# A smaller opening block, and two normalisations over spans of superblocks

## The edit

The opening block keeps the constants (moved to functions, otherwise the same), four loads of tokens on two queues, and the first values of the first norm's seven semaphores. All other loads are issued in the first norm's block, by the sync engine and ScalarE, and the other first values are given there too, by TensorE (47) and by the sync engine (59). Both norms do the small operations, the root and the reciprocal over spans of 1, 3 and 4 superblocks, with four buffers for the normalised tiles instead of two. The weights' low parts move from GpSimd to the vector engine. Of K and V only the last block of 128 keys of each chunk is cleared.

```diff
+def x_parts(i):
+    return 0 if i == 0 else 1 if i < SB_TILES else i // 2
+X_PARTS = [sum(x_parts(i) == n for i in range(NSB)) for n in range(NSB // 2)]
+def load_tokens(eng, s, i):
+    r = slice(i * SB_TILES, (i + 1) * SB_TILES)
+    eng.dma_start(s.x[:, r, :], s.sources["tokens"][:, r, :]).then_inc(s.s_x[x_parts(i)], 16)
+def load_on_sp(sp, s):
+    of = s.sources
+    for i in range(4, NSB):
+        load_tokens(sp, s, i)
+    sp.dma_start(s.wv[:, :, :], of["wv"]).then_inc(s.s_wqkvo, 16)
+    for to, name in ((s.cos, "cos"), (s.sin, "sin")):
+        sp.dma_start(to[:, :], of[name]).then_inc(s.s_rope, 16)
...
+def load_on_act(act, s):
+    for to, name in ((s.wq, "wq"), (s.wk, "wk")):
+        act.dma_start(to[:, :, :], s.sources[name]).then_inc(s.s_wqk, 16)
+    for to, of in s.small:
+        act.dma_start(to[:, :], of).then_inc(s.s_small, 16)
+def first_values(eng, s, stages):
+    for stage in stages:
+        for signal in s.signals[stage].values():
+            eng.sem_inc(signal, START)
+AT_ONCE = ("window", "norm1")
...
-    nc.gpsimd.memset(s.K[:, :, :], 0.0)
-    nc.gpsimd.memset(s.V[:, :, :, :, :], 1.0)
+    nc.gpsimd.memset(s.K[:, :, SB:], 0.0)
+    nc.gpsimd.memset(s.V[:, :, SB_TILES, :, :], 1.0)
...
+        SPANS, XBUF = [(0, 1), (1, 4), (4, NSB)], 4
-            def statistics(i):
-                r = tiles(i)
-                if first:
-                    dve.wait_ge(s.s_x[i // 2], 32)
-                if collect:
-                    combine(nc, ch, s, got, i, 1)
-                for t in range(r.start, r.stop):
-                    ins = nc.vector.bn_stats(stats[:, t, :], s.x[:, t, :])
+            def statistics(n):
+                for i in range(*SPANS[n]):
+                    r = tiles(i)
+                    if first:
+                        dve.wait_ge(s.s_x[x_parts(i)], 16 * X_PARTS[x_parts(i)])
+                    if collect:
+                        combine(nc, ch, s, got, i, 1)
+                    for t in range(r.start, r.stop):
+                        ins = nc.vector.bn_stats(stats[:, t, :], s.x[:, t, :])
                 ch.link(ins)
+                r = span(n)
                 me, mo, ve, vo = (stats[:, r, k] for k in (1, 4, 2, 5))
...
+            for n in range(len(SPANS) + 1):
+                if n < len(SPANS):
+                    statistics(n)
+                if n > 0:
+                    normalise(n - 1)
+                if first and n == 1:
+                    for k, (w, high, low) in enumerate(((s.wq, s.wqh, s.wql), (s.wk, s.wkh, s.wkl))):
+                        dve.wait_ge(S["high"], START + k + 1)
+                        nc.vector.tensor_tensor(low[:, :, :], w[:, :, :], high[:, :, :].bitcast(F32), ALU.subtract)
...
-                act.wait_ge(s.s_wqkvo, 64)
-                for w, high in ((s.wq, s.wqh), (s.wk, s.wkh)):
-                    nc.scalar.copy(high[:, :, :], w[:, :, :]).then_inc(S["high"], 1)
+                load_on_act(act, s)
+            for n in range(len(SPANS) + 1):
+                if n < len(SPANS):
+                    act.wait_ge(S["var"], START + n + 1)
+                    nc.scalar.activation(tmp[:, 0, span(n)], tmp[:, 5, span(n)], ACT.Sqrt).then_inc(S["std"], 1)
+                if first and n == 0:
+                    act.wait_ge(s.s_wqk, 32)
+                    for w, high in ((s.wq, s.wqh), (s.wk, s.wkh)):
+                        nc.scalar.copy(high[:, :, :], w[:, :, :]).then_inc(S["high"], 1)
...
+            if first:
+                first_values(pe, s, AT_ONCE)
...
         if first:
+            @block.sync
+            def _(sp):
+                load_on_sp(sp, s)
+                first_values(sp, s, [stage for stage in s.signals if stage not in ("norm0", *AT_ONCE)])
             @block.gpsimd
             def _(pool):
                 window_constants(nc, pool, s)
-                for n, (w, high, low) in enumerate(((s.wq, s.wqh, s.wql), (s.wk, s.wkh, s.wkl))):
-                    pool.wait_ge(S["high"], START + n + 1)
-                    nc.gpsimd.tensor_tensor(low[:, :, :], w[:, :, :], high[:, :, :].bitcast(F32), ALU.subtract)
...
                 def _(sp):
-                    for i in range(NSB):
...
+                    for i in (0, 2):
+                        load_tokens(sp, s, i)
                 def _(pe):
-                    for of_stage in s.signals.values():
-                        for signal in of_stage.values():
-                            pe.sem_inc(signal, START)
+                    first_values(pe, s, ("norm0",))
                 def _(act):
...
+                    for i in (1, 3):
+                        load_tokens(act, s, i)
```

More of the change, by code:

```diff
@@ L104 @@
 }
+def x_parts(i):
[11 more added lines that the diff above has]
+        sp.dma_start(to[:, :], of[name]).then_inc(s.s_rope, 16)
+    sp.dma_start(s.bv[:, :, :], of["bv"].unsqueeze(0).to_broadcast([P, CHUNKS, P])).then_inc(s.s_rope, 16)
+    sp.dma_start(s.bo[:, :], of["bo"].unsqueeze(0).to_broadcast([P, HID])).then_inc(s.s_rope, 16)
+    sp.dma_start(s.wo[:, :, :], of["wo"]).then_inc(s.s_wqkvo, 16)
+    sp.dma_start(s.wb[:, :], of["wb"]).then_inc(s.s_late, 16)
+    sp.dma_start(s.b2[:, :, :], of["b2"].unsqueeze(0).to_broadcast([P, EXPERTS, HID])).then_inc(s.s_late, 16)
@@ new lines, in load_on_act, with constants_on_pool @@
+def load_on_act(act, s):
[8 more added lines that the diff above has]
+AT_ONCE = ("window", "norm1")
+def constants_on_pool(nc, pool, s):
+    nc.gpsimd.memset(s.ident[:, :], 0.0).then_inc(s.s_const, 1)
+    pool.wait_ge(s.s_const, 1)
+    nc.gpsimd.affine_select(out=s.ident[:, :], in_=s.ident[:, :], compare_op=ALU.not_equal,
+                            fill=1.0, base=0, pattern=[[-1, P]],
+                            channel_multiplier=1).then_inc(s.s_const, 1)
+    nc.gpsimd.memset(s.before[:, :], 1.0).then_inc(s.s_count, 1)
+    nc.gpsimd.iota(s.number[:, :], pattern=[[1, GROUPS]], base=0, channel_multiplier=0).then_inc(s.s_count, 1)
+    pool.wait_ge(s.s_count, 2)
+    nc.gpsimd.affine_select(out=s.before[:, :], in_=s.before[:, :], compare_op=ALU.is_gt, fill=0.0,
+                            base=0, pattern=[[1, P]], channel_multiplier=-1)
+    nc.gpsimd.tensor_copy(s.groupno[:, :], s.number[:, :])
+    for k in range(TOPK):
+        nc.gpsimd.iota(s.ids[:, k, :].bitcast(I32), pattern=[[P, TILES]], base=k * TILES * P,
+                       channel_multiplier=1)
@@ L108, in window_constants, with constants_on_vector @@
+def constants_on_vector(nc, s):
+    nc.vector.memset(s.zeros[:, 0:HID], 0.0)
+    nc.vector.memset(s.zeros[:, HID:HID + 1].bitcast(U32), NOWHERE)
+    nc.vector.memset(s.zeros[:, HID + 1:], 0.0).then_inc(s.s_zero, 1)
+    nc.vector.memset(s.ones[:, :], 1.0)
+    nc.vector.memset(s.padded[:, 0:SB_TILES, :], 0.0)
+    for e in range(EXPERTS):
+        nc.vector.memset(s.iota[:, e:e + 1], float(e))
+        nc.vector.memset(s.base[:, e:e + 1], float(e * BLOCKS * GROUP))
 def window_constants(nc, pool, s):
@@ L158, in norm_stage @@
         S = s.signals[f"norm{tag}"]
-        xn = m.sb(f"xn{tag}", [P, 2, SB_TILES, P])
+        xn = m.sb(f"xn{tag}", [P, XBUF, SB_TILES, P])
         if collect:
@@ L165, in tiles, with span @@
             return slice(i * SB_TILES, (i + 1) * SB_TILES)
+        def span(n):
+            return slice(SPANS[n][0] * SB_TILES, SPANS[n][1] * SB_TILES)
         def normalised(i):
-            return xn[:, i % 2, :, :]
+            return xn[:, i % XBUF, :, :]
         if collect:
@@ L198, in statistics, with normalise @@
                 nc.vector.tensor_scalar(tmp[:, 5, r], tmp[:, 4, r], EPS, None, ALU.add).then_inc(S["var"], 1)
[L200 to L216, removed]
+            def normalise(n):
+                dve.wait_ge(S["std"], START + n + 1)
+                ch.link(nc.vector.reciprocal(rstd[:, span(n)], tmp[:, 0, span(n)]))
+                for i in range(*SPANS[n]):
+                    if i >= XBUF:
+                        dve.wait_ge(S["tp"], START + i - XBUF + 1)
+                    for k in range(SB_TILES):
+                        t = i * SB_TILES + k
+                        ins = nc.vector.tensor_scalar(normalised(i)[:, k, :], s.x[:, t, :], mean[:, t:t + 1],
+                                                      rstd[:, t:t + 1], ALU.subtract, ALU.mult)
+                    ins.then_inc(S["xn"], 1)
+            for n in range(len(SPANS) + 1):
[7 more added lines that the diff above has]
+                        nc.vector.tensor_tensor(low[:, :, :], w[:, :, :], high[:, :, :].bitcast(F32), ALU.subtract)
         @block.scalar
@@ L220, in _ @@
             if first:
-                act.wait_ge(s.s_wqkvo, 64)
-                for w, high in ((s.wq, s.wqh), (s.wk, s.wkh)):
-                    nc.scalar.copy(high[:, :, :], w[:, :, :]).then_inc(S["high"], 1)
[L224 to L230, removed]
+                load_on_act(act, s)
[7 more added lines that the diff above has]
+                        nc.scalar.copy(high[:, :, :], w[:, :, :]).then_inc(S["high"], 1)
```

(27 more changed lines are left out.)

## What the kernel has to compute

```python
x = x + attn_a(layernorm(x))   # 16 heads of 64, q/k/v with biases, rotary, window of 128, out projection
x = x + ffn(layernorm(x))      # router, top 2 of 8 experts, hidden width 512, gelu
x = x + attn_b(layernorm(x))   # one head of 128, causal-type mask over the whole sequence
x = x + ffn(layernorm(x))

def layernorm(x, eps=1e-05):
    m = mean(x, -1); v = var(x, -1)
    return (x - m) / sqrt(v + eps)
```

## The kernel as it stood

| | before |
|---|---|
| median of 3 runs, us | 1597.03 (1594.3 to 1600.15) |
| the profiled execution, us | 1602.1 |
| its span, us | 1600.3 |
| busy in the span: PE, DVE, ACT, POOL | 81%, 67%, 57%, 49% |
| opening block and first norm: 57 us, of them PE busy, DVE busy | 8.94, 35.94 |
| second norm: 42 us, of them PE busy, DVE busy | 8.90, 33.97 |
| granted TensorE clock from 57 to 300, 300 to 600, 600 to 846 us | 0.94, 0.99, 0.96 |
| granted clock from 1097 to 1380 us (full attention) | 0.89 |
| the input loads' data flow from about 1.5 to about 24 us | up to 431 GB/s |

### Its profile

One profiled execution on the slowest core, in us unless ns is written; L12 is line 12 of the kernel. 1 busy time (PEld: TensorE's weight loads), 2 busy tenths in 40 slices (PEclk: granted clock), 3 DMA queues, 4 the chain that ended last, 5 costly groups with the idle time before them and its releaser, 6 DMA issues. The chain is left out here.

```text
span 1600.3 us, 34684 instructions
## 1 busy us (share of the span) xinstructions
PE 1295.0 (81%) x9684; PEld 1015.8 (63%) x9684; DVE 1071.1 (67%) x3751; ACT 909.5 (57%) x2312; POOL 789.2 (49%) x814
## 2 busy tenths in 40 slices
PE   0699999999999999999982888916977886188891
PEld 0467666766766776676661888903765666188890
DVE  5666776877877788776864455556886878445563
ACT  1277777768777686767752544513764666044450
POOL 4357667676676857757672354510022223434451
PEclk9899999999999999999995989957999899598996
DMA  5699995000000000000004112130000000121215
GB/s 191 117 206 198 204 203 107 1 7 7 4 11 0 15 1 7 8 2 13 1 14 135 56 57 59 55 105 0 1 14 14 14 18 25 35 65 52 62 55 158
DMA packets 129390, 91.84 MB, mean 57 GB/s; under 512 B 9115, under 2 KB 122030, under 8 KB 128992
## 3 DMA queue, kind: packets, MB, share of 16 engines
q1 hardware_dynamic: 118848, 71.32, 20.3%
q0 software_dynamic: 9248, 16.94, 3.2%
q10 hardware_dynamic: 1152, 2.13, 0.4%
HBM read 30.86 MB, written 61.64 MB: 58 GB/s over the span
## 5 line engine op out<-in xcount | busy, mean ns | idle before, releaser
L812 DVE CUSTOM_DVE_ANT_0 sc<-ps,mask 128x256 f32<-128x256 f32 x518 | 198.6, 420 | 161.4 <-PE ps L627 137.8
L734 ACT ACTIVATE sc<-sc,mx 128x256 f32<-128x256 f32 x516 | 256.9, 501 | 40.0 <-DVE mx L812 39.4
L962 POOL TENSOR_TENSOR rot<-rot,sin 128x512 f32<-128x512 f32 x132 | 183.6, 1391 | 191.0 <-DVE rot L821 191.0
L1109 POOL DMA_INDIRECT yt<-yo,xt x160 | 160.3, 1002 | 197.5 <-DVE yo L1209 167.4
L441 POOL DMA_INDIRECT xg<-r_xw,r_slot x128 | 127.2, 994 | 170.7 <-DVE r_slot L418 136.1
L742 ACT COPY pT<-pt 128x512 f32<-128x512 f32 x257 | 150.1, 584 | 103.2 <-PE pt L637 95.2
L627 PE MATMUL ps<-K,Q 64*128 64x256 f32 x1036 | 193.1, 435 | 15.2 <-DVE mx L812 15.2
L1169 ACT ACTIVATE hT<-ph,b 128x256 f32<-128x256 f32 x320 | 125.4, 475 | 86.5 <-PE ph L1132 86.5
L637 PE MATMUL pt<-ident,sc 128*128 128x128 f32 x1028 | 171.3, 290 | 1.5 <-ACT sc L734 1.3
L650 PE MATMUL po<-pT,V 128*64 128x128 f32 x2048 | 171.5, 289 | 0.0
L637 PEld LDWEIGHTS pt<-ident,sc 128*128 128x128 f32 x1028 | 109.7, 142 | 86.2 <-issue 57.6
(11 more groups left out here) (236 smaller groups left out, 2767.9 us busy)
## 6 DMA issues: line engine op xcount, KB each, us to landing
xg<-zeros SPq DMA_DIRECT2D x76, 520.0 KB, 10.8
xt<-xg SPq DMA_DIRECT2D x80, 130.0 KB, 2.1
got<-yt SPq DMA_DIRECT2D x32, 256.0 KB, 4.5
yt<-yo,xt POOLq DMA_INDIRECT x160, 2.3
x<-in_hidden SPq DMA_DIRECT2D x8, 256.0 KB, 8.1
xg<-r_xw,r_slot POOLq DMA_INDIRECT x128, 2.3
w<-in_w SPq DMA_DIRECT2D x1, 2048.0 KB, 8.7
out_x<-x SPq DMA_DIRECT2D x8, 256.0 KB, 4.0
```

The lines of the kernel that those rows point to most:

```text
L734: nc.scalar.activation(sc[:, b, h, :], sc[:, b, h, :], ACT.Exp, scale=-1.0, bias=mx[:, b, h:h + 1], accum_out=ls[:, c % 2, b, h:h + 1]).th ...
L812: nc.vector.tensor_tensor_reduce(sc[:, b, h, :], ps[:, h, 0:2 * P], (mask0 if b == 0 else mask)[:, :], -float(HD) ** -0.5, 3e38, ALU.add, ...
L962: nc.gpsimd.tensor_tensor(rot[:, which, :], rot[:, which, :], s.sin[:, pos(sb)], ALU.mult).then_inc(S["pool"], 1)
L1109: nc.gpsimd.indirect_dma_start(out=s.yt, out_offset=bass.IndirectOffsetOnAxis(ap=xt[:, k, r, HID:HID + 1].bitcast(U32), axis=0), in_=yo[:, ...
```

## Expected

The prediction took the opening, first norm and second norm as serial with the two large attention stages, so savings there reach the total: 1597 - 26 (window stage starting earlier) - 5 (second norm) = 1566 us, between 1559 and 1576.

## Measured

The edit saved 2.4% of the run time.

The changed kernel takes 1557.47 us, the median of four runs (1557.04 to 1558.58), against 1598.59 us for the kernel before in its four runs (1594.3 to 1600.42). The ratio is 0.9759, with a 95% interval from 0.9732 to 0.9787: 34 to 43 us less. The profiled executions have spans of 1600.3 and 1555.8 us, 44.5 us apart, which is more than the typical difference, so a stage's difference between them is not all due to the change. The forecast counted from 1597 us, the median of the first three runs.

A forecast was written before the change was run, and what follows sets the result against it.

The forecast's parts named there:

- The opening: Opening block: without the wait for TensorE's 113 first values, statistics start at about 4.5 us instead of 18.43, saving 14 us.
- GpSimd beside the vector engine: First norm: smaller clears and moving the weights' low parts off GpSimd end a vector-engine stall of about 12 us.
- 12 us of stall: First norm: vector-engine time lost beside GpSimd's clears and low parts, claimed to go, about 12 us.
- 2.5 us of new work: First norm: the weights' low parts on the vector engine, two operations of about 1.2 us each, added cost.
- 2 us of waiting for weights: First norm: added wait of about 2 us because weights now load behind tokens.
- The chains in the first norm: First norm: three chains of small operations replace eight, one takes 1.1 us, so 5 us go.
- The second norm: Second norm, between experts and full attention: the same chain goes five times, 5.5 us, of which 5 are counted.
- The 0.5 us that the prediction took off for a tighter run of transposes at the end: Second norm's end: only 5 of 5.5 us counted, as four transposed superblocks trail the last normalisation more tightly.
- The prediction's strongest way to slower: Attention stages: granted clock from 0.94-0.99 to about 0.90 over 790 us, costing some 45 us; slower had chance 0.02.

## Afterwards

### Why the prediction was right, and where it fell short

The kernel became faster because waits and stalls went that lay ahead of the two attention stages, with nothing beside them: 29.1 of the roughly 41 us in the opening block and the first norm, 6.6 us in the second norm. The largest single cause was TensorE's queue, which gave 113 semaphores their first value and held all engines meanwhile: about 14 us. The forecast was 1566 us, and 1557.47 us were measured, just under the low end of 1559. It forecast 31 us of gain; about 41 came.

**The opening: right.** The prediction said that the vector engine waits for 113 increments of semaphores on TensorE's queue, and that 14 us go. The statistics start at 4.47 instead of 18.43 us, 13.96 less. With all increments put back on that queue, and the loads left spread out, the statistics started at 18.43 us again and the window stage 14.18 us later.

**GpSimd beside the vector engine: right in kind, near in size by luck.** The prediction counted 12 us of stall, less 2.5 us of new work and 2 us of waiting for weights: 7.5 net. With the full clears and the low parts put back on GpSimd, the window stage started 6.30 us later; a 0.17 us operation took 4.03 us beside the clear of K. The first normalisation began 8.6 us later there (19.29 instead of 10.71), and 2.3 us came back as the vector engine no longer made the low parts (11.74 to 14.01 in the changed kernel, as counted). So the stall was worth 8.6 us and not 12; about 1.3 us of it remain beside the small clears, which the prediction took for harmless as they end before normalisation begins. And the 2 us of waiting for weights did not come: there is no idle time ahead of the low parts. Two terms that were too large, with opposite signs, partly cancelled. With the first norm taken one superblock at a time the wait did come, 1.03 us. The Trainium skill, page SBUF — State Buffer, section "Who interferes with whom", says that a vector instruction in a two-port mode and a GpSimd instruction block each other for a whole instruction, while one with at most one SBUF input outside these modes isn't blocked. The traces agree: before the change a normalisation of four tiles took 5.12 us beside GpSimd's work and 1.11 without it, while the statistics took 0.87 us both beside GpSimd's clear of the masks and without it.

**The chains in the first norm: the step that was too small.** The prediction gave 5 us to five chains of 1.1 us. With the first norm alone back to single superblocks the window stage started 7.44 us later. Beyond the chains stand the 1.03 us wait, tighter statistics (16 tiles in 3.19 us, or 0.20 per tile, against 0.22 in groups of four) and a shorter end, from the last normalisation to the next stage 1.60 instead of 2.06 us. The three undone parts return 14.18, 6.30 and 7.44 us, together 27.92 of 29.13; about 1.2 us belong to no single one. The prediction had 26 here (its own terms, 14, 7.5 and 5, give 26.5), 3.1 too few.

**The second norm: mechanism right, size short.** Forecast 5 us, measured 6.57, and 6.29 when it alone was undone. A chain was worth 1.20 and not 1.10 us: from normalisation to normalisation a superblock took 4.48 us before (1070.15 to 1074.63), and in a span it takes 2.23 for sum and statistics and 1.05 for normalising. Five of these are 6.0 us. The 0.5 us that the prediction took off for a tighter run of transposes at the end had the wrong sign: TensorE's clock rose there, transposes that took 1.1 us took 0.66, and from the last normalisation to the next stage it is 1.60 instead of 2.05 us.

**What the sum left out: the clock at the start of full attention.** Spans also gather the transposes. In the second norm those of the last seven superblocks run within 7.1 us (1048.59 to 1055.70), the granted clock goes from 0.50 to 1.00 meanwhile, and it stands at its high level, 2.4 GHz, when the next stage's products begin; before the change it was at 1.2 GHz (0.50 in the eight us ahead of full attention). In the first eight us of full attention the granted clock was 0.68 before and 1.00 after, and its first product of scores came 13.66 and 11.33 us into the stage: 2.33 us. With single superblocks in the second norm and unread products that kept TensorE busy to the end, the clock was at 1.00 and the product came after 11.33 us; where these products stopped after the sixth superblock, the clock had fallen at the boundary, and it came after 13.52 us. All four traces with spans in the second norm had it after 11.33 or 11.34 us. The Trainium skill, page TensorE: Matmul & The Clock Gate, section "What's actually happening", says that the default is the low level and that recent activity releases the high one, which these runs bear out.

**The same at the window stage comes only at times.** In the pair before and after, the first query projection is read 4.84 and 3.14 us after the start of the window stage, 1.7 us less. But of the six traces whose first norm works over spans, three show 3.14 or 3.15 us and three show 4.49, 4.51 and 4.57, and kernels that are the same up to there show either; the two with single superblocks show 4.84 and 5.26. In all six the last transposes took 0.66 us, so the clock was high ahead of the boundary; in three it was low at the first product behind it, or fell within one us. This gain is thus between 0.3 and 1.7 us against the execution before the change, and the instructions up to there don't settle which of the two an execution gets.

Added up: 29.13 + 6.57 + 2.33 = 38.0 us, with 0.3 to 1.7 us from the start of the window stage 38.3 to 39.7, within the measured 34 to 43. The prediction's strongest way to slower, a lower clock in the attention stages, did not come; the mean granted clock was 0.908 before and 0.911 after. Its price was low besides: from a mean of 0.966 (0.94, 0.99 and 0.96 in its three parts) to 0.90 over 790 us, with TensorE busy for 96% of them, is some 55 us by this estimate and not 45.

**What stays open.** The window stage took 4.65 us less in the pair of traces. Beyond what its start gives this can't be put down to the change: four executions of kernels that are the same up to the end of that stage took 775.5, 777.0, 783.0 and 786.1 us in it. Of full attention's 3.58 us only the first 2.33 are shown: of the four executions with spans in the second norm three took 296.2 us in full attention and one 299.2, with the clock at 1.00 at the start of each. With single superblocks in the second norm four buffers for normalised tiles instead of two gave nothing (41.52 us against 41.80, of which 0.29 lie ahead of the first sum); what two buffers would cost with spans was not tried.

### What to carry to other kernels

Look at what ends a block that all engines must leave together: here a queue that does no arithmetic held five engines for 14 us, and none of it shows as busy time. Count small chained operations, not their elements, and widen them over several tiles once the first tile is on its way; keep large GpSimd writes away from normalisations on the vector engine. Where a busy stage follows a thin one on TensorE, look at the clock at the boundary: having the thin stage's last products close together was worth 2.3 us at the start of full attention in all four traces that had it, but at the start of the window stage only in three of six.

### What the runs showed of the hardware beyond that

- An increment of a semaphore on TensorE's queue costs between 0.147 and 0.156 us by this estimate: going from 7 to 113 of them moved the start of the next block from 2.81 to 18.39 us (GpSimd's first operation in it), 15.6 us over 106, where the 2.81 us may have been set by another engine; and all 113 fit between 0.79 and 18.39 us.
- A chain of seven small operations and a reciprocal took 1.25 us up to the normalisation on 16 columns (the reciprocal on twelve) and 1.10 on four.
- The high clock can go after short idle times. With TensorE idle for 1.36 us, then 0.66 us of transposes, then 0.58 us idle, transposes of four tiles went from 0.66 back to 1.12 us. And behind the same transposes and the same 1.08 us of idle time, the first products of the window stage took 0.46 us in one execution and 0.76 in another.
- Ahead of the window stage the profile's clock column shows 1.00 in every trace, also where transposes of four tiles took 1.12 us, as they did at 0.50 in the second norm. There the durations tell the level, and not the column.
- The time of a stage that doesn't change moves by more than one per cent between executions (775.5 to 786.1 us), while the second experts took 180.66 to 180.85 us in all eight traces. Stage lengths between fixed instructions told apart differences that the totals could not: with the extra products stopped after the sixth superblock the total fell as forecast, for a reason that lay mostly in the window stage, ahead of the place of the change.
